# Last chunk of a mixture-of-experts kernel: loads split over two queues, one block summed by ScalarE and GpSimd, one store moved ahead of the loads

## The chip, the cores and the metric

The kernel runs on one core of a Trainium2 chip. The metric is the device time of one execution in microseconds (us). Engines are named as in the profile: PE (TensorE matmul), PEld (its weight load), DVE (VectorE), ACT (ScalarE), POOL (GpSimd), SP (SyncE); SPq and POOLq are the instruction queues of SP and POOL.

## What is computed

The input is `x` with 64 graphs of 128 nodes and 128 features, float32. A graph-attention layer is added to it, then a mixture of 16 experts, of which each token uses its best two. The part that the change touches is the last line of this cut reference: the weighted sum of two expert results into each token.

```python
x = x + gnn(layernorm(x), adj, W, a)            # elu(softmax(masked leaky_relu) @ Wh)
h = layernorm(x)
logits = h @ gate_w + gate_b                    # 16 experts
top_probs, top_idx = top_k(softmax(logits), 2)  # renormalised to sum 1
hidden = silu(h @ w1[e]) * (h @ w2[e])          # for each chosen expert e
expert_out = hidden @ w3[e]
x = x + sum over the two choices of top_prob * expert_out
```

## The kernel before

All 64 blocks of 128 tokens stay in SBUF in `x_all`. After the attention layer each token's row is scattered by POOL into a DRAM buffer sorted by expert (`dispatched_rows`). Then 143 tiles of 128 rows (`TILES`) run through a software pipeline over PE, ACT and DVE. For each tile SP loads the rows, PE does the two layers, ACT copies the result `y` out of PSUM (line 974), and POOL scatters its rows back by token into a second DRAM buffer, `expert_results` (line 547), which raises the semaphore `y_out[n % U]` once it has landed.

The results are added to `x_all` in nine chunks, with ends at blocks 8, 16, 24, 32, 40, 48, 56, 60 and 64 (`ENDS`). Chunk 8, the last, has four blocks, 60 to 63. For a chunk `c`, SP's `load_results(c)` (lines 476 to 481) first waits until the scatters of the tiles that the chunk can need have landed (`wait_results`, line 471), then until the chunk three before has been summed (its space in `res` is used again), and issues one DMA for each piece (line 480). Chunks 0 to 7 have two pieces each; chunk 8 has four of one block, 128 KB each, and each has a semaphore of its own (`tail_in`).

DVE's `add_result(c, i)` (lines 1324 to 1340) does one block and one of the two choices `k`: one instruction at line 1334, `x_all = res * gate + x_all`, 128x128. A piece is done with `k` = 0 for its blocks and then `k` = 1, with a wait on `first_added` between them. The end of a chunk raises `sum_done`; in chunk 8 the end of piece 1 raises it too. SP's `store(c)` (lines 485 to 489) waits on `sum_done` and writes the chunk's blocks to `out`; chunk 8 is written in two halves of two blocks.

SP's instruction stream is one list in program order, and a wait holds all that stands behind it. After the last tile's rows it reads: load 6, store 5, load 7, store 6, load 8, store 7, store 8 (two halves), then a wait until all stores have landed. POOL's stream ends with the scatter of tile 142, ACT's with the copy of its `y`.

Of the kernel before, what the change touches and what calls it, by code (L numbers as in the profile page):

```python
# [25 lines left out]
ALU = mybir.AluOpType  # L26
# [9 lines left out]
def gnn_moe_kernel(nc, x, adj, gnn_w, gnn_a, gate_w, gate_b, w1, w2, w3, out):  # L36
# [7 lines left out]
    K = 2  # L44
# [46 lines left out]
    with ctx:  # L91
# [3 lines left out]
        def sem(name):  # L95
            return ctx.enter_context(nc.semaphore(name))
# [212 lines left out]
        y_copied = sem("y_copied")  # L309

        first_added = sem("first_added")
        sum_done = sem("sum_done")

        def wait(eng, s, value):
# [25 lines left out]
        def tiles(body, first):  # L340

            for n in range(first, TILES + W3_BEHIND):
                body(n)
# [30 lines left out]

        def piece_in(c, i):
            return (tail_in[i], 16) if c == CHUNKS - 1 else (res_in[c % RES][i], c // RES * 16 + 16)

        def pieces(c):

            n = blocks(c) // (4 if c == CHUNKS - 1 else 2)  # L380
            return [(b, b + n) for b in range(0, blocks(c), n)]
# [12 lines left out]
        @block.sync  # L394
        def _(sp):
            x_v = x.rearrange("b n f -> n b f")
            adj_v = adj.rearrange("b n m -> n b m")

            def load_x(g):
                wait(sp, x_in[g % A], g // A * 16)  # L400
                sp.dma_start(group(x_all, g),
                             x_v[:, g * Q:(g + 1) * Q, :]).then_inc(x_in[g % A], 16)

            def load_adj(g):
                wait(sp, mask_done, g - A + 1)
                sp.dma_start(adj_s[:, g % A, :].rearrange("p (q m) -> p q m", q=Q),
                             adj_v[:, g * Q:(g + 1) * Q, :]).then_inc(adj_in[g % A], 16)

            def load_w12(e):
                wait(sp, w12_centred, e - S + 1)  # L410
                for k, w in enumerate((w1, w2)):
                    sp.dma_start(w12_raw[:, e % S, k * H:(k + 1) * H], w[e, :, :]).then_inc(w12_in[e % S], 16)

            def load_w3(e):
                sp.dma_start(w3s[:, e * (2 * D):(e + 1) * (2 * D)].rearrange("p (c d) -> p c d", c=2),
                             w3[e, :, :].rearrange("(c p) d -> p c d", c=2)).then_inc(w3_in, 16)

            load_x(0)
            sp.dma_start(gw[:, :], gnn_w).then_inc(gnn_in, 16)
            sp.dma_start(a_col[:, :], gnn_a.rearrange("(k f) o -> f (k o)", k=2),  # L420
                         allow_slow_non_contiguous=True).then_inc(gnn_in, 16)
            load_adj(0)
            load_x(1)
            load_adj(1)
            load_x(2)
            load_adj(2)
            load_x(3)
            load_adj(3)
            sp.dma_start(gate_ws[:, :], gate_w).then_inc(gate_in, 16)
            sp.dma_start(bias_row[:, :], gate_b.rearrange("(a e) -> a e", a=1)).then_inc(gate_in, 16)  # L430

            assert E == GROUPS
            for g in range(A, 2 * A):
                load_x(g)
            for e in range(S):
                load_w12(e)
            for g in range(A, GROUPS):
                load_adj(g)
                do(load_x, g + A)
                if g - 10 >= S:  # L440
                    load_w12(g - 10)
                load_w3(g - A)
            for e in range(GROUPS - 10, E):
                load_w12(e)
            for e in range(E - A, E):
                load_w3(e)


            sp.wait_ge(pool_const, 1)
            sp.wait_ge(dve_const, 1)  # L450
            sp.dma_start(rows_dram[E * REGION:E * REGION + P, :], zero_rows[:, :]).then_inc(filled, 16)

            def load_rows(n):
                if n == EARLY_TILES:
                    sp.wait_ge(table_done, 1)
                first = sp.value_load(table_at(early_r, table_r, n), min_val=0, max_val=E * REGION)  # L456
                if n == 0:
                    for k in range(K):
                        sp.wait_ge(early_sent[k], 16 * Q * EARLY_GROUPS)
                if n == EARLY_TILES:  # L460
                    sp.wait_ge(filled, 16 * (E + 1))
                    for k in range(K):
                        sp.wait_ge(late_sent[k], 16 * Q * (GROUPS - EARLY_GROUPS))
                wait(sp, hid_done, n - V + 1)
                sp.dma_start(rows_at(n, 0, ROW), rows_dram[bass.ds(first, P), :]).then_inc(rows_in[n % V], 16)  # L465

            res_v = result_dram.rearrange("(n b k) d -> n b k d", k=K, n=N)

            def wait_results(first, last):
                for n in range(max(first, last - U + 1), last + 1):  # L470
                    sp.wait_ge(y_out[n % U], (n // U + 1) * 16)

            def results_need(c):
                return min(last_tile_of(max(c, EARLY)), TILES - 1)

            def load_results(c):
                wait_results(0 if c == 0 else results_need(c - 1) + 1, results_need(c))
                wait(sp, sum_done, c - RES + 1)
                for i, (b, end) in enumerate(pieces(c)):
                    sp.dma_start(res[:, c % RES, b:end, :, :], res_v[:, STARTS[c] + b:STARTS[c] + end, :, :])\  # L480
                        .then_inc(piece_in(c, i)[0], 16)

            out_v = out.rearrange("b n f -> n b f")

            def store(c):
                ends = (STARTS[c], STARTS[c] + blocks(c) // 2, ENDS[c]) if c == CHUNKS - 1 else (STARTS[c], ENDS[c])
                for i, (b, end) in enumerate(zip(ends, ends[1:])):
                    sp.wait_ge(sum_done, c + 1 + i)
                    sp.dma_start(out_v[:, b:end, :], x_all[:, b:end, 0:D]).then_inc(out_done, 16)

            sp.wait_ge(early_done, 1)
            for n in range(TILES):
                load_rows(n)
                if n == FILL_AT:
                    fill_up(sp, 0, E // 2)
                    fill_up(sp, E // 2, E)
                for c in range(CHUNKS):
                    if RES_AT[c] == n:
                        load_results(c)
                    if STORE_AT[c] == n:  # L500
                        store(c)
            for c in range(6, CHUNKS):
                load_results(c)
                store(c - 1)
            store(CHUNKS - 1)
            sp.wait_ge(out_done, 16 * (CHUNKS + 1))

        @block.gpsimd
        def _(pool):
# [35 lines left out]
            for n in range(TILES):  # L545
                pool.wait_ge(y_copied, n + 1)
                nc.gpsimd.indirect_dma_start(  # L547
                    out=result_dram, out_offset=bass.IndirectOffsetOnAxis(
                        ap=dest[:, n:n + 1].bitcast(U32), axis=0),
                    in_=y_at(n), in_offset=None, bounds_check=NOWHERE - 1, oob_is_err=False,  # L550
                ).then_inc(y_out[n % U], 16)

        @block.tensor
        def _(pe):
# [313 lines left out]
        def _(act):  # L868
# [231 lines left out]
            tile(0)  # L1100
            tile(1)
            tiles(tile, 2)

        @block.vector
        def _(dve):
# [217 lines left out]
            def add_result(c, i):  # L1323
                part, j = divmod(i, K * blocks(c) // len(pieces(c)))
                first, end = pieces(c)[part]
                k, j = divmod(j, end - first)
                b = first + j
                if j == 0 and k == 0:
                    dve.wait_ge(*piece_in(c, part))
                if j == 0 and k == 1:  # L1330
                    dve.wait_ge(first_added, c * 2 + part + 1)
                at = STARTS[c] + b
                xb = x_all[:, at, 0:D]
                added = nc.vector.scalar_tensor_tensor(xb, res[:, c % RES, b, k, :], gate[:, k, at:at + 1], xb,  # L1334
                                                       ALU.mult, ALU.add)
                if b == end - 1:
                    if k == 0:
                        added.then_inc(first_added, 1)
                    elif part == len(pieces(c)) - 1 or (c == CHUNKS - 1 and part == 1):
                        added.then_inc(sum_done, 1)  # L1340

            def tile(step):
# [350 lines left out]
            for c in range(CHUNKS):  # L1693
                if ADD_AT[c] >= TILES + W3_BEHIND:
                    for i in range(K * blocks(c)):
                        add_result(c, i)


_INS = ["x", "adj", "L0_gnn_W", "L0_gnn_a", "L0_ffn_gate_w", "L0_ffn_gate_b", "L0_ffn_w1", "L0_ffn_w2", "L0_ffn_w3"]
# [18 lines left out]
```

## Time and profile before

| | us |
|---|---|
| median of 3 runs | 388.75 |
| lowest and highest | 388.5, 388.81 |
| the profiled execution | 388.17 |
| its span, first to last instruction | 386.4 |
| PE busy | 353.0 (91%) |
| DVE busy | 319.4 (83%) |
| POOL busy | 265.7 (69%) |
| ACT busy | 264.3 (68%) |

The busy shares are means over the whole span. The change lies in the last 18 us of it, in which PE does nothing after its last tile, so the views that matter are those of that stretch: the chain of work that ended last, and the timelines of SP, POOL and DVE.

### The profile page before, as it was taken

To read this page: it belongs to the slowest core of one execution; us is meant where nothing else is said; L and a number is where in the kernel's file an instruction comes from. 1 tells how busy PE (TensorE), PEld (TensorE's weight loads), DVE (VectorE), ACT (ScalarE), POOL (GpSimd) and SP (SyncE) were. 2 spreads that over 40 slices of the span, in tenths; PEclk is the share of its full clock that TensorE was granted. 3 is DMA by queue.
4 is the path that set the end of the run, shared out by engine and by line. 5 is a ranking of instruction groups with operands and counts; after the bars stand their busy time and mean duration, and the time that the engine had idled before them with its cause. 6 is when DMAs were issued, how large, how long until landed. Compare 5 with 4: busy or idle time off the path is not lost.

```text
span 386.4 us, 11335 instructions
## 1 busy us (share of the span) xinstructions
PE 353.0 (91%) x2518; PEld 293.9 (76%) x2518; DVE 319.4 (83%) x1584; ACT 264.3 (68%) x842; POOL 265.7 (69%) x286
## 2 busy tenths in 40 slices
PE   6899999999999878899999999999999999999920
PEld 2687877788777755687888888888888888888810
DVE  4999999999998974797777777777766988888882
ACT  2599989999899774455555555555567777778710
POOL 2005777777777777777777777777777777777771
PEclk9999999999999998999999999999999999999975
DMA  7971463553222355455434433333378285655853
GB/s 214 304 211 58 124 186 121 161 157 110 78 84 84 106 160 126 111 137 133 113 99 111 113 105 98 99 96 105 93 226 296 78 249 162 175 184 155 271 172 109
DMA packets 69425, 55.80 MB, mean 144 GB/s; under 512 B 9288, under 2 KB 63184, under 8 KB 69362
## 3 DMA queue, kind: packets, MB, share of 16 engines
q1 hardware_dynamic: 60690, 38.09, 36.8%
q0 software_dynamic: 8672, 17.00, 13.0%
q8 instruction: 24, 0.39, 0.5%
q14 instruction: 39, 0.32, 0.3%
HBM read 32.73 MB, written 23.29 MB: 145 GB/s over the span
## 4 chain that ended last, share of the span: by engine, by line
PE 51%; SPq 3%; issue 3%; DVE 3%; DMA 2%; ACT 2%; POOL 1%; POOLq 0%; DVEq 0%; ACTq 0%
PE bank L752 23%; PE bank L721 15%; PE bank L743 7%; PE bank L733 4%; SPq L390 2%; POOL expert_results L547 1%; DMA rows<-dispatched_rows 1%; DVE x_all L1334 1%; SPq L465 1%; DMA expert_results<-y,dest 1%; DMA work<-expert_results 1%; SPq L456 1%; PE bank L657 1%; ACT L1090 0%; DVE work L1226 0%
## 5 line engine op out<-in xcount | busy, mean ns | idle before, releaser
L536 POOL DMA_INDIRECT dispatched_rows<-x_all,pos x128 | 123.5, 965 | 68.0 <-issue 37.8
L547 POOL DMA_INDIRECT expert_results<-y,dest x143 | 140.2, 980 | 43.6 <-issue 34.1
L752 PE MATMUL bank<-w_split,xT_hi 128*128 x286 | 126.0, 440 | 0.3 <-DVE xT_lo L1367 0.3
L960 ACT ACTIVATE silu<-bank,rows 128x256 f32<-128x256 f32 x143 | 67.8, 474 | 73.4 <-PE bank L752 73.4
L1347 DVE SCALAR_TENSOR_TENSOR hid<-bank,rows,silu 128x256 f32<-128x256 f32 x143 | 69.1, 483 | 43.0 <-ACT silu L960 36.0
L721 PE MATMUL bank<-w3s,hidT 128*128 x572 | 88.8, 278 | 1.2 <-DVE end_i L1562 1.1
L721 PEld LDWEIGHTS bank<-w3s,hidT 128*128 128x128 f32 x572 | 75.1, 191 | 15.9 <-issue 4.1
L752 PEld LDWEIGHTS bank<-w_split,xT_hi 128*128 128x128 f32 x286 | 54.6, 191 | 7.2 <-issue 0.5
L752 PE MATMUL bank<-w_split,xT_lo 128*128 x143 | 57.2, 400 | 0.0
L743 PE MATMUL bank<-ident,hid 128*128 128x128 f32 x286 | 54.7, 273 | 0.0
L1334 DVE SCALAR_TENSOR_TENSOR x_all<-work,gate,x_all 128x128 f32<-128x128 f32 x128 | 38.6, 347 | 6.0 <-DMA work<-expert_results 5.6
L974 ACT ACTIVATE y<-bank 128x128 f32<-128x128 f32 x143 | 39.7, 277 | 5.3 <-PE bank L721 3.8
L1367 DVE TENSOR_TENSOR xT_lo<-bank,xT_hi 128x128 fp32r<-128x128 f32 x143 | 40.3, 282 | 0.8 <-ACT xT_hi L969 0.8
L733 PE MATMUL bank<-ident,rows 128*128 128x128 f32 x143 | 39.5, 276 | 0.6 <-DMA rows<-dispatched_rows 0.6
L969 ACT ACTIVATE xT_hi<-bank 128x128 fp32r<-128x128 f32 x143 | 38.4, 269 | 2.2 <-PE bank L733 2.0
L743 PEld LDWEIGHTS bank<-ident,hid 128*128 128x128 f32 x286 | 36.1, 143 | 0.6 <-DVE hid L1347 0.5
L1363 DVE COPY hidT<-bank 128x256 f32<-128x256 f32 x86 | 36.0, 418 | 0.7 <-PE bank L743 0.6
L752 PEld LDWEIGHTS bank<-w_split,xT_lo 128*128 128x128 f32 x143 | 27.8, 194 | 0.0
L733 PEld LDWEIGHTS bank<-ident,rows 128*128 128x128 f32 x143 | 20.3, 142 | 8.4 <-DMA rows<-dispatched_rows 1.5
L921 ACT ACTIVATE work<-work,neg_max 128x128 f32<-128x128 f32 x64 | 24.8, 400 | 0.2 <-DVE neg_max L1207 0.2
L1357 DVE SCALAR_TENSOR_TENSOR dest<-rows,expert_of 128x1 int32<-128x1 f32 x110 | 23.3, 212 | 0.0
L981 ACT ACTIVATE hidT<-bank 128x256 f32<-128x256 f32 x57 | 22.0, 385 | 0.1
(157 smaller groups left out, 608.7 us busy)
## 6 DMA issues: line engine op xcount, KB each, us to landing
rows<-dispatched_rows SPq DMA_DIRECT2D x143, 65.5 KB
work<-expert_results SPq DMA_DIRECT2D x14, 512.0 KB, 4.2
x_all<-in_x SPq DMA_DIRECT2D x16, 256.0 KB, 4.5
work<-in_adj SPq DMA_DIRECT2D x16, 256.0 KB, 4.3
w_raw<-in_L_ffn_w SPq DMA_DIRECT2D x32, 128.0 KB, 3.1
out<-x_all SPq DMA_DIRECT2D x7, 512.0 KB
expert_results<-y,dest POOLq DMA_INDIRECT x143, 2.3
w3s<-in_L_ffn_w SPq DMA_DIRECT2D x16, 128.0 KB
```

The source lines that it names most:

```text
L536: nc.gpsimd.indirect_dma_start(out=rows_dram, out_offset=bass.IndirectOffsetOnAxis(ap=pos[:, g, k, q:q + 1].bitcast(U32), axis=0), in_=x_a ...
L547: nc.gpsimd.indirect_dma_start(out=result_dram, out_offset=bass.IndirectOffsetOnAxis(ap=dest[:, n:n + 1].bitcast(U32), axis=0), in_=y_at(n ...
L721: last = nc.tensor.matmul(y_ps[n % 2][:, 0:D], hidT[:, n % R, c * P:(c + 1) * P], w[:, c * D:(c + 1) * D], start=(c == 0), stop=(c == 1))
L733: nc.tensor.transpose(xT_ps[n % 2][:, 0:P], rows_at(n, 0, D), ident[:, :]).then_inc(xT_done, 1)
L743: last = nc.tensor.transpose(gT_ps[n % 2][:, c * P:(c + 1) * P], hid[:, n % 2, c * P:(c + 1) * P], ident[:, :])
L752: last = nc.tensor.matmul(mlp_ps[n % 2][:, :], rows_part[:, n % 2, :], w[:, w_part:w_part + 2 * H], start=(k == 0), stop=(k == 2))
L960: nc.scalar.activation(silu[:, n % 2, :], mlp_ps[n % 2][:, 0:H], ACT.Silu, scale=rows_at(n, RSTD, RSTD + 1)).then_inc(silu_done, 1)
L969: nc.scalar.activation(xT_hi[:, n % 2, :], xT_ps[n % 2][:, 0:P], ACT.Copy).then_inc(xT_hi_done, 1)
L974: nc.scalar.activation(y_at(n), y_ps[n % 2][:, 0:D], ACT.Copy).then_inc(y_copied, 1)
L1334: added = nc.vector.scalar_tensor_tensor(xb, res[:, c % RES, b, k, :], gate[:, k, at:at + 1], xb, ALU.mult, ALU.add)
L1347: nc.vector.scalar_tensor_tensor(hid[:, n % 2, :], mlp_ps[n % 2][:, H:2 * H], rows_at(n, RSTD, RSTD + 1), silu[:, n % 2, :], ALU.mult, ALU ...
L1367: nc.vector.tensor_tensor(xT_lo[:, n % 2, :], xT_ps[n % 2][:, 0:P], xT_hi[:, n % 2, :].bitcast(F32), ALU.subtract).then_inc(xT_lo_done, 1)
```

## The change

SP issues only pieces 0 and 2 of chunk 8. Pieces 1 and 3 are issued from ACT's queue, behind waits of ACT's own on the last 36 scatters (one for each `y_out` semaphore) and on `sum_done`. Piece 1 (block 61) is no longer summed by DVE: ACT multiplies its two halves by the gates in place, and POOL adds them to `x_all` one after the other. DVE skips that block, so it does 6 instructions at line 1334 for chunk 8 in place of 8. The first half store of chunk 8 now waits on DVE's part 0 and on both of POOL's adds (`pool_added`); that wait is written ahead of both halves. In SP's list, store 7 comes ahead of load 8.

```diff
+        def load_piece(eng, c, i):
+            res_v = result_dram.rearrange("(n b k) d -> n b k d", k=K, n=N)
+            b, end = pieces(c)[i]
+            eng.dma_start(res[:, c % RES, b:end, :, :], res_v[:, STARTS[c] + b:STARTS[c] + end, :, :])\
+                .then_inc(piece_in(c, i)[0], 16)
+
+        def wait_results(eng, first, last):
+            for n in range(max(first, last - U + 1), last + 1):
+                eng.wait_ge(y_out[n % U], (n // U + 1) * 16)
...
             def load_results(c):
-                wait_results(0 if c == 0 else results_need(c - 1) + 1, results_need(c))
+                wait_results(sp, 0 if c == 0 else results_need(c - 1) + 1, results_need(c))
                 wait(sp, sum_done, c - RES + 1)
-                for i, (b, end) in enumerate(pieces(c)):
-                    sp.dma_start(res[:, c % RES, b:end, :, :], res_v[:, STARTS[c] + b:STARTS[c] + end, :, :])\
-                        .then_inc(piece_in(c, i)[0], 16)
+                for i in ((0, 2) if c == CHUNKS - 1 else (0, 1)):
+                    load_piece(sp, c, i)
...
                     sp.wait_ge(sum_done, c + 1 + i)
+                    if c == CHUNKS - 1:
+                        sp.wait_ge(pool_added, K)
                     sp.dma_start(out_v[:, b:end, :], x_all[:, b:end, 0:D]).then_inc(out_done, 16)
...
-            for c in range(6, CHUNKS):
-                load_results(c)
-                store(c - 1)
-            store(CHUNKS - 1)
+            load_results(6)
+            store(5)
+            load_results(7)
+            store(6)
+            store(7)
+            load_results(8)
+            store(8)
...
+            c = CHUNKS - 1
+            xb = x_all[:, STARTS[c] + 1, 0:D]
+            for k in range(K):
+                pool.wait_ge(scaled, k + 1)
+                wait(pool, pool_added, k)
+                nc.gpsimd.tensor_tensor(xb, xb, res[:, c % RES, 1, k, :], ALU.add).then_inc(pool_added, 1)
...
+            wait_results(act, 0, TILES - 1)
+            act.wait_ge(sum_done, CHUNKS - RES)
+            for i in (1, 3):
+                load_piece(act, CHUNKS - 1, i)
+            c = CHUNKS - 1
+            at = STARTS[c] + 1
+            act.wait_ge(gate_done, 1)
+            act.wait_ge(piece_in(c, 1)[0], 16)
+            for k in range(K):
+                r = res[:, c % RES, 1, k, :]
+                nc.scalar.activation(r, r, ACT.Copy, scale=gate[:, k, at:at + 1]).then_inc(scaled, 1)
...
-                    dve.wait_ge(first_added, c * 2 + part + 1)
+                    dve.wait_ge(first_added, c * 2 + part + (1 if part == 0 or c < CHUNKS - 1 else 0))
...
-                    elif part == len(pieces(c)) - 1 or (c == CHUNKS - 1 and part == 1):
+                    elif part == len(pieces(c)) - 1 or (c == CHUNKS - 1 and part == 0):
                         added.then_inc(sum_done, 1)
...
                     for i in range(K * blocks(c)):
-                        add_result(c, i)
+                        if c < CHUNKS - 1 or i // K != 1:
+                            add_result(c, i)
```

## Rows read from the trace of the kernel before

**Rows 1.** The chain that ended last, its end in order of time: start us, us, what.

```profile
367.74 0.29 ACT y L974
...
368.08 0.95 POOL expert_results L547
...
377.16 2.10 DMA expert_results<-y,dest
...
379.40 2.04 DMA work<-expert_results
...
381.46 0.36 DVE x_all L1334
...
381.85 0.63 DVE x_all L1334 x2
...
383.81 0.35 DVE x_all L1334
```

**Rows 2.** Timeline of SP's queue, 379 us to the end: start us, us, instruction.

```profile
379.40 0.32 SPq L480 DMA_DIRECT2D work<-expert_results  x1
...
380.72 0.43 SPq L480 DMA_DIRECT2D work<-expert_results  x1
...
381.19 0.43 SPq L489 DMA_DIRECT2D out<-x_all  x1
...
382.88 0.39 SPq L489 DMA_DIRECT2D out<-x_all  x1
...
384.19 0.37 SPq L489 DMA_DIRECT2D out<-x_all  x1
```

**Rows 3.** Waits of SP's queue from 380 us on: total, times, longest, us.

```profile
SPq L91 <- DMA out<-x_all: 1.5, 1, 1.5
```

**Rows 4.** Timeline of DVE, 367 us to the end.

```profile
367.54 8.36 DVE L1334 SCALAR_TENSOR_TENSOR x_all<-work,gate,x_all 128x128 f32<-128x128 f32 x28
381.46 2.69 DVE L1334 SCALAR_TENSOR_TENSOR x_all<-work,gate,x_all 128x128 f32<-128x128 f32 x8 [5.57 <-DMA work<-expert_results]
```

**Rows 5.** Line 480, its last four issues singly: issue ns; time to landing.

```profile
DMA to landing us min/median/max: 2.0/2.0/2.0
...
L480 SPq DMA_DIRECT2D work<-expert_results x1: 427/427/427, 379.8 to 379.8; - x1
...
L480 SPq DMA_DIRECT2D work<-expert_results x1: 432/432/432, 380.2 to 380.2; - x1
...
DMA to landing us min/median/max: 2.2/2.2/2.2
...
DMA to landing us min/median/max: 2.5/2.5/2.5
```

**Rows 6.** Stretches: length; busy us (instructions) by engine; PEclk, DMA share, GB/s.

```profile
376.30:378.30 2.00, 0.00 (x0) 0.00 (x0) 0.00 (x0) 0.00 (x0) 1.52 (x2) 0.50 0.02 0
...
380.60:381.40 0.80, 0.00 (x0) 0.00 (x0) 0.00 (x0) 0.00 (x0) 0.00 (x0) 0.50 0.84 257
...
382.20:383.40 1.20, 0.00 (x0) 0.00 (x0) 1.13 (x5) 0.00 (x0) 0.00 (x0) 0.50 0.93 291
```

**Rows 7.** ACT's groups by shape, 300 us to the end: busy us, mean ns.

```profile
L960 ACT ACTIVATE silu<-bank,rows 128x256 f32<-128x256 f32 x45 | 21.3, 474 | 14.3 <-PE bank L752 14.3
L981 ACT ACTIVATE hidT<-bank 128x256 f32<-128x256 f32 x47 | 18.1, 385 | 0.1
L974 ACT ACTIVATE y<-bank 128x128 f32<-128x128 f32 x48 | 13.3, 277 | 1.6 <-PE bank L721 1.3
```

**Rows 8.** Timeline of ACT, its last instruction.

```profile
369.43 0.28 ACT L974 ACTIVATE y<-bank 128x128 f32<-128x128 f32 x1 [0.43 <-PE bank L721]
```

**Rows 9.** POOL's groups by shape, whole span: busy us, mean ns, idle before, releaser.

```profile
L547 POOL DMA_INDIRECT expert_results<-y,dest x143 | 140.2, 980 | 43.6 <-issue 34.1 <-ACT y L974 9.4
...
L515 POOL TENSOR_SCALAR_AFFINE_SELECT ident<-ident 128x128 f32<-128x128 f32 x1 | 0.3, 284 | 0.2 <-POOL before L513 0.2
```

**Rows 10.** Line 1334 over the whole span: duration ns least, median, most.

```profile
L1334 DVE SCALAR_TENSOR_TENSOR x_all<-work,gate,x_all x128: 335/346/417, 297.2 to 383.8; 128x128 f32<-128x128 f32 x128
```

More of the change, by code:

```diff
@@ L311, in gnn_moe_kernel @@
         first_added = sem("first_added")
+        pool_added = sem("pool_added")
+        scaled = sem("scaled")
         sum_done = sem("sum_done")
@@ L465, in load_rows @@
                 sp.dma_start(rows_at(n, 0, ROW), rows_dram[bass.ds(first, P), :]).then_inc(rows_in[n % V], 16)
[L467 to L471, printed above, removed]
             def results_need(c):
```

## The prediction

> **What bounds the kernel now.** The chain that ended last comes first, read from its end, since the whole change lies behind the last tile. There the reader is to see five links in a row with nothing beside them: POOL's last scatter is issued at 377.16 and lands after 2.10 us; SP, which waited for it, issues the first load of chunk 8 at 379.40; that load lands after 2.04 us; DVE starts at 381.46 and adds to 384.16, when the last instruction (383.81, 0.35 us) ends [rows 1]. The timeline of SP adds the last link: the second half store is issued at 384.19, 0.03 us after DVE's end [rows 2], and SP then waits 1.5 us for it to land [rows 3]. From 384.19 to the end of the span, 386.4, is 2.2 us, which no edit touches. Only what brings the issue at 384.19 forward shortens the kernel, and I call that time the mark. Everything before 379.26, when the last scatter lands, is out of reach: POOL's scatters come before POOL's new work in its program order, and ACT's and DVE's tile work is unchanged.
>
> Then the views that say what could bound it instead. The eight adds of chunk 8 take 2.69 us without a gap, and DVE was idle for 5.57 us before them, waiting for the first load [rows 4]. The single issues of line 480 show the four loads going out 0.32 to 0.43 us apart and landing 2.0, 2.2, 2.2 and 2.5 us after issue [rows 5], so at 381.44, 381.97, 382.44 and 383.22 (the starts are 379.40, 379.77, 380.24 and 380.72; the first and the last stand in [rows 2], the middle two, rounded, in [rows 5], whose 2.2 us holds for both). The busy shares of the stretches show the DMA engines at 0.84 at 257 GB/s while SP alone issues the loads [rows 6].
>
> **The change part by part.** *Store 7 moved ahead.* It removes SP's issue at 381.19 (0.43 us) [rows 2] from behind the loads. That issue is over at 381.62, long before SP needs to issue the first half store at 382.88, so it is no term of the chain. In its new place its `sum_done` wait opens at 375.90, when DVE's 28 adds end (367.54 + 8.36) [rows 4], and load 8 behind it on SP's queue can't start before 379.26; the margin is 3.3 us against an issue of 0.43 us. Its 256 KB then move in a stretch in which the DMA engines are busy for a share of 0.02 [rows 6]. What it takes off the tail is its data: from 382.20 to 383.40 the engines stand at 0.93 [rows 6], and the fourth load, 2.5 us to landing against 2.2, seems to share with it. Up to 0.3 us for that load; nothing on its own, since DVE reached that piece later than it landed.
>
> *DVE does 6 adds, not 8.* A middle piece costs DVE 0.63 + 0.03 us [rows 1]. If the data were there, DVE would end at 381.46 + 0.36 + 0.03 + 2 x 0.66 + 0.35 = 383.52, that is 0.64 us earlier (384.16 - 383.52). But DVE now reaches piece 2 at about 382.13 (the first piece's last add pipelined with it, 0.28 us after 381.85), and piece 3 at 382.79, and by the old landings they come at 382.44 and 383.22. So the loads become part of the chain.
>
> *Half of the loads from ACT.* SP's four issues in a row become two and two. ACT's last work, a y copy, ends at 369.43 + 0.28 = 369.71 [rows 8]; its 36 waits stand in the idle stretch up to 379.26, and only the last of them opens then, so ACT should issue at about 379.40, as SP does. Bounds: if the two queues' issues run one after the other, the landings are the old ones with 0 to 0.3 us off the last: 382.44 for piece 2, 382.92 to 383.22 for piece 3. DVE then does piece 2's first add to 382.81, its second from 382.84, piece 3's first from 383.11 (0.27 later, pipelined) or 383.24, and ends at 383.84 to 383.97. If they run beside each other, all four move at once: 512 KB at 257 / 0.84 = 306 GB/s is 1.71 us against 2.04 us at 257 GB/s, so the last lands some 0.33 us earlier than an undisturbed fourth at 382.92, at 382.6; but piece 0 now shares the engines with piece 1 and lands between 381.44 and 381.97, say 381.67, which pushes DVE's start by 0.23 us. DVE then ends at 381.69 + 0.36 + 0.03 + 0.35 (piece 0's second add), waits for piece 2 to 382.6, and needs 0.35 + 0.03 + 0.63 + 0.03 + 0.35 = 1.39 us from there at most: 383.99; with piece 2 at 382.44 it is 383.83. Both ends meet at about 383.88, so DVE gives back 0.28 us, and the two prices of the issue hardly matter.
>
> The Trainium skill, "DMA: Bandwidth & Descriptors", section "Issuing engines are not separate DMA queues", says that transfers issued by different engines end up on the same 16 DMA engines and mix, so that a second issuer saves issue time alone. It speaks against this part; by it the end is 383.88, without sharing it would be 383.52, and the row with the share of 0.84 sides with it.
>
> *Piece 1 by ACT and POOL.* It lands between 381.67 and 381.97; I take 381.90. ACT: a copy of 128x128 takes 0.277 us, and at 128x256 the instruction with a scale from memory takes 474 ns against 385 without, 0.09 us more [rows 7], so one scaling is estimated at 0.37 us: done at 382.30. The second runs on behind it and is done before POOL needs it. POOL starts 0.05 us after ACT's end in the one handover that the trace shows (368.03 to 368.08) [rows 1], or 0.24 us after its own write [rows 9]. No row shows POOL adding two tensors. The nearest, a pass over 128x128 float32 with one input, takes 0.284 us [rows 9]: that is the lower bound, twice that for two inputs (0.57) the likely upper one, and the scatter's 0.98 us [rows 9] the far one. I take 0.43, midway and nearest to the one-input row. Sum: 382.35 + 0.43 + 0.15 (the wait on its own first add) + 0.43 = 383.36; with the bounds, 382.35 + 0.28 + 0.05 + 0.28 = 382.96 to 382.54 + 0.57 + 0.24 + 0.57 = 383.92.
>
> *The wait on POOL in SP's queue.* Behind it stand both half stores. The first goes out at 383.38, takes 0.39 us [rows 2], and SP is free at 383.80; the second needs DVE's 383.88. So the mark is 383.90 against 384.19: 0.29 us off. That its data now follows the first half's at once costs little: the halves are 0.5 us apart, about what 128 KB takes at 257 GB/s.
>
> **The rivals.** *POOL is the new bound (slower).* The mark equals the later of DVE's end and POOL's end plus 0.43 us (store issue and gaps). From 382.30 on, two adds with their gaps may take 1.46 us, 0.73 each, before the mark is back at 384.19. At the scatter's price, 0.98 us with 0.30 us (43.6 / 143) before each [rows 9], POOL ends at 384.86 and the mark is 385.30: 1.1 us slower, 389.85. For it: the add has no row, and POOL has run nothing but scatters since the first microseconds. Against: its plain passes took 0.2 to 0.3 us.
>
> *DVE and POOL hold each other up.* Both work in SBUF at once on two inputs each. If an add on POOL and one on DVE can't run together, each of POOL's two adds pushes DVE's chain by up to its 0.43 us, and POOL waits up to 0.35 us for the DVE add before it. DVE then ends at 383.88 + 0.86 = 384.74 at worst, about 384.45 where a gap of DVE's takes part of it: the mark is 0.3 to 0.55 us later than before, 389.05 to 389.3. Against: line 1334 took 335 to 417 ns in all 128 cases [rows 10], most of them beside POOL's scatters; but a scatter is no arithmetic, so this is weak. The Trainium skill, "SBUF — State Buffer", section "Who interferes with whom", has this rule: a DVE instruction with two SBUF inputs contends with a GpSimd instruction that reads SBUF, and the second waits for the whole of the first. No run here shows it yet.
>
> *The full gain.* Loads land early enough that DVE never waits, and POOL is near its lower bound: the mark is 383.52 + 0.03, 0.64 us off, 388.1.
>
> *The split does nothing.* If ACT issues late by more than 0.5 us (no row shows a DMA issue on ACT), piece 1 and with it POOL's end move by as much, and the gain is gone: 388.75.
>
> **How the numbers follow.** The span goes from 386.4 to 386.1. The profiled execution took 388.17, 1.77 us around its span, and 0.58 us less than the median of the runs; the same step off the median gives 388.75 - 0.29 = 388.46, predicted as 388.45. Chances: forecast 0.45 (388.2 to 388.7), DVE and POOL in each other's way 0.25, POOL as the bound 0.12, the full gain 0.08, no effect 0.10. The range reaches from the full gain with the runs' own spread (388.1 - 0.1) to 389.4, which holds the mutual hold-up and leaves out most of the slow POOL: 388.0 to 389.4. About 0.2%, 0.78 us, is what a measurement of this kernel can tell from no change. Even the full gain, 0.64 us, stays within it, so faster by more has 0.06; slower by more needs POOL at over 1.1 us an add or an add of both rivals: 0.12; the same 0.82.
>
> **What would show it.** Right: the loads of pieces 1 and 3 on ACT's queue from about 379.4 after the landing of the last scatter (counted here from 379.26); six adds on DVE with a short idle before piece 2, released by the load; POOL's two adds over by about 383.4; the second half store issued some 0.3 us earlier, its 2.2 us to the end unchanged. Wrong: adds at line 1334 of over 0.42 us, or POOL's adds that begin only when one of DVE's ends (the hold-up); SP waiting on POOL and not on DVE ahead of its last two issues (POOL the bound); piece 0 landing later than 2.3 us after its issue (more sharing than I took). If the time moves by more than 0.8 us either way and POOL's adds are short, the cause lies ahead of 379.26, and the argument that nothing there is touched is what failed.

## The result: 2.7 us slower, and where the span ends now

| | before | changed |
|---|---|---|
| median of 6 runs, us | 389.04 | 391.75 |
| lowest and highest | 388.5, 389.72 | 390.99, 392.31 |
| ratio, 95% interval | | 1.0072, 1.0057 to 1.0087 |
| profiled execution, its span | 388.17, 386.4 | 391.7, 390.0 |

The prediction was 388.45, range 388.0 to 389.4: no change that can be measured. The kernel is slower by 2.7 us, outside the range.

The chain of the changed kernel that ended last (start us, us, what), to be read against [rows 1]:

```profile
377.53 2.33 DMA expert_results<-y,dest
...
380.00 2.61 DMA work<-expert_results
...
382.64 0.36 DVE x_all L1362
...
383.02 0.91 DVE x_all L1362 x2
...
384.78 0.35 DVE x_all L1362
```

The links are the same as before, and DVE ends at 385.13 (384.78 + 0.35). The first load takes 2.61 us to land, not 2.04, and the first pair of adds 0.91 us, not 0.63. But from 385.13 to the end of the span are 4.87 us, where before had 2.24 (384.16 to 386.4). That is the main loss, and it lies behind the last link of the view that the prediction started from. The waits of SP's queue from 385 us on (total, times, longest, us), against [rows 3], show it:

```profile
SPq L91 <- PEq L91: 2.7, 1, 2.7
SPq L91 <- DMA out<-x_all: 1.5, 1, 1.5
```

The store lands in 1.5 us as before. Then SP waits 2.7 us at the closing barrier. The same wait in the kernel before:

```profile
SPq L91 <- PEq L91: 0.2, 1, 0.2
```

Line 91 stands for the closing instructions of the block, which no line of the kernel writes: each engine ends with a DRAIN and meets the others at a barrier. These instructions in the kernel before (count, duration in ns, first and last start in us):

```profile
L91 POOLq DRAIN  x1: 12958/12958/12958, 370.6 to 370.6; - x1
...
L91 SPq DRAIN  x1: 7/7/7, 386.2 to 386.2; - x1
```

and in the changed kernel:

```profile
L91 POOLq DRAIN  x1: 5835/5835/5835, 383.9 to 383.9; - x1
...
L91 SPq DRAIN  x1: 7/7/7, 387.2 to 387.2; - x1
```

POOL's last instruction before (start us, us):

```profile
377.16 0.97 POOL L547 DMA_INDIRECT expert_results<-y,dest  x1 [0.30 <-issue]
```

and its last two in the changed kernel:

```profile
383.37 0.96 POOL L568 TENSOR_TENSOR x_all<-x_all,work 128x128 f32<-128x128 f32 x2 [4.87 <-ACT work L1130]
```

The DRAIN stands in POOL's queue, which runs ahead of POOL, so it begins early and what counts is its end. Before: 370.6 + 12.96 = 383.6, some 5.4 us after the last scatter's end on POOL (377.16 + 0.97 = 378.13), and 2.6 us ahead of SP's own DRAIN. Changed: 383.9 + 5.84 = 389.7, again 5.4 us after POOL's last instruction, the second add, which ends at 384.33; now SP stands at 387.2 and waits for it. So the added instruction on POOL did not lengthen the DRAIN. It moved POOL's last instruction 6 us later, and the DRAIN's 5.4 us came out from under the stores.

The profiled spans differ by 3.6 us, the medians by 2.7: 0.37 (the last scatter is issued at 377.53, not 377.16), 0.23 (it lands after 2.33 us, not 2.10), 0.57 (the first load), -0.20 (DVE, 2.52 us from landing to end, not 2.72), 2.63 (behind DVE's end). The 0.37 is within what single profiles differ by: in e9 the last scatter is issued at 376.97, in e11 at 378.69. The part that hangs on the tail's own work is the middle three, 0.60 in all.

### The profile page after: what moved, and what is told of

The parts are those of the page before. It is cut to its first block, busy times and chain, and to the rows that moved or that the text cites. A ratio compares the mean times of both kernels' runs of the same rounds, so it can differ in the third digit from the quotient of the medians.

```text
span 390.0 us, 11359 instructions
## 1 busy us (share of the span) xinstructions
PE 353.6 (91%) x2518; PEld 294.0 (75%) x2518; DVE 318.9 (82%) x1582; ACT 264.7 (68%) x844; POOL 266.7 (68%) x288
## 4 chain that ended last, share of the span: by engine, by line
PE 49%; SPq 8%; issue 3%; DMA 3%; POOL 1%; DVE 1%; ACT 0%; POOLq 0%
PE bank L769 22%; PE bank L738 15%; PE bank L760 7%; PE bank L750 4%; SPq L468 3%; SPq L477 2%; SPq L402 2%; DMA rows<-dispatched_rows 1%; POOL expert_results L557 1%; PE bank L674 1%; DMA work<-expert_results 1%; DVE x_all L1362 1%; DMA expert_results<-y,dest 1%; SPq L427 0%; SPq L399 0%
```

## The experiments

The theories: *drain* (POOL's closing DRAIN sets the end), *tail* (the loss is in the loads and adds) and *upstream* (it was made before the last scatter). Ratios are to the kernel before on the same chip, with 95% intervals.

**e1: only the store moved.**

```diff
-            for c in range(6, CHUNKS):
-                load_results(c)
-                store(c - 1)
-            store(CHUNKS - 1)
...
+            store(6)
+            store(7)
+            load_results(8)
+            store(8)
```

> Store 7 stands ahead of load 8 on SP's queue; nothing else is changed. Drain theory (the end of the changed kernel is set by GpSimd's closing DRAIN, which takes 5.4 us after GpSimd's last instruction): no change, within 0.3 us of before, since GpSimd's last instruction is still the last scatter. Tail theory (the loss lies in the work after the last scatter: loads that land 0.6 us later from two queues, VectorE and GpSimd in each other's way): no change either, at most 0.3 us faster. Upstream theory (the loss was made before the last scatter): no change.

Ratio 0.9999 (0.9984 to 1.0014). The fourth load landed after 2.2 us, not 2.5, as the prediction had it, and that was worth nothing.

**e2: only the loads split.** The changed kernel with the old order of the stores and no sum on ACT and POOL.

```diff
-                for i, (b, end) in enumerate(pieces(c)):
...
+                for i in ((0, 2) if c == CHUNKS - 1 else (0, 1)):
+                    load_piece(sp, c, i)
...
+            wait_results(act, 0, TILES - 1)
+            act.wait_ge(sum_done, CHUNKS - RES)
+            for i in (1, 3):
+                load_piece(act, CHUNKS - 1, i)
```

> Pieces 1 and 3 of the last chunk are loaded from ScalarE's queue; VectorE sums all four blocks and the store stands where it stood. Drain theory: GpSimd is not touched, so what is left is the late landing: 0.3 to 0.7 us slower than before, not 2.7. Tail theory: most of the 2.7 us is here, 1.5 to 2.7 us slower. Upstream theory: slower by about 0.4 us if ScalarE's added waits are the cause.

Ratio 1.0006 (0.9993 to 1.0019), 0.2 us. The first load landed after 2.38 us (2.04 before). No sign of 2.7 us.

**e3: only the sum on ACT and POOL.** All loads on SP, stores in the old order.

```diff
-                        add_result(c, i)
+                        if c < CHUNKS - 1 or i // K != 1:
+                            add_result(c, i)
...
+                nc.scalar.activation(r, r, ACT.Copy, scale=gate[:, k, at:at + 1]).then_inc(scaled, 1)
...
+                nc.gpsimd.tensor_tensor(xb, xb, res[:, c % RES, 1, k, :], ALU.add).then_inc(pool_added, 1)
```

> All loads on SP as before, store where it stood; block 61 is scaled by ScalarE and added by GpSimd. Drain theory: the second load lands at 381.97 on before's clock, two scalings and two adds with handovers end near 383.5, the DRAIN ends 5.4 us later at 388.9, so the span is 2.5 us over before's 386.4: 2.0 to 2.9 us slower. Tail theory without the drain: VectorE does two adds fewer and is held up by 0.4 us, so no change or 0.2 us faster.

Ratio 1.0078 (1.0049 to 1.0106), 3.0 us. The whole loss comes with the sum alone.

**e4: the changed kernel without POOL's closing DRAIN.**

```diff
-        block = ctx.enter_context(nc.Block())
+        block = ctx.enter_context(nc.Block(no_gpsimd_drain=True))
```

> The changed kernel with the block's closing GpSimd DRAIN left out (the other engines still drain and meet at the closing barrier; SP's wait on all stores is unchanged). Drain theory: the end falls back to the landing of the last store, 387.05 plus 0.2 us on the changed kernel's clock, so 2.4 to 2.8 us faster than the changed kernel and 0 to 0.9 us slower than before. Tail and upstream theories: the time stays 2.7 us over before.

Ratio 1.0022 (1.001 to 1.0034); 389.67 us beside 391.75 for the changed kernel. POOL's closing DRAIN is gone from the trace and SP waits 0.2 us at the barrier again. That is 2.1 us of the loss, where 2.4 to 2.8 were expected. The other 0.8 us are still there, so the drain theory holds for most of it and not for all.

**e5: the kernel before without that DRAIN.** The same edit.

> The kernel before with the block's closing GpSimd DRAIN left out. Drain theory: GpSimd's last instruction ends at 378.1, so its DRAIN was over at 383.5, 2.7 us ahead of the landing of the last store: no change, within 0.3 us of before. Rival (the DRAIN costs something wherever it stands, by what it does to the DMA engines or the closing barrier): 1 us or more faster.

Ratio 1.0002 (0.9991 to 1.0012). Where POOL is done early the DRAIN costs nothing.

**e7 and e8: one late instruction on POOL, in the kernel before.** Nothing reads its result.

```diff
+            pool.wait_ge(tail_in[0], 16)           # e7;  e8: pool.wait_ge(sum_done, CHUNKS + 1)
+            nc.gpsimd.memset(tick[:, :], 0.0)      # 128x1
```

> The kernel before with one more GpSimd instruction at its end: a memset of one unused column, after the first load of chunk 8 has landed (381.46 on before's clock). No result depends on it. Drain theory: it ends near 381.7, the DRAIN 5.4 us later at 387.1, so the span ends near 387.3: 0.9 us slower. Rival (the two adds themselves, or their use of SBUF, made the 2.7 us): no change.

> The same memset, but after VectorE has summed the first half of chunk 8 (382.86 on before's clock). Drain theory: 1.4 us later than with the first load, so the span ends near 388.7: 2.3 us slower than before. Rival (the adds themselves): no change.

e7, the timeline of POOL and the closing DRAIN:

```profile
382.50 0.10 POOL L555 MEMSET tick<- 128x1 f32 x1 [3.43 <-DMA work<-expert_results]
```

```profile
L91 POOLq DRAIN  x1: 5498/5498/5498, 382.5 to 382.5; - x1
```

e8, the timeline of POOL and SP's waits:

```profile
384.22 0.10 POOL L555 MEMSET tick<- 128x1 f32 x1 [6.13 <-DVE x_all L1338]
```

```profile
SPq L91 <- PEq L91: 3.7, 1, 3.7
```

The DRAIN takes 5.5 us from the memset's start in both, and SP waits for it, 0.9 us in e7 and 3.7 in e8. A memset of 0.10 us costs 0.8 us in e7 (ratio 1.002, 1.0008 to 1.0032) and 3.6 us in e8 (1.0092, 1.0071 to 1.0112; two runs). The expectation of e8 named the wrong event: with nine chunks the count it waited for is that of the second half of chunk 8, not the first, so the memset came at 384.22 and not near 382.9. For that start the theory gives 384.2 + 5.5 + 0.2 = 389.9 for the span, and 389.9 was measured. So neither adds nor their data are needed: the time of POOL's last instruction alone sets this part of the loss.

**e6: the changed kernel without the sum.** Loads split, store moved, DVE adds all four blocks.

> The changed kernel without the sum on ScalarE and GpSimd: loads split over the two queues, store 7 ahead of load 8, VectorE sums all four blocks. Drain theory: the DRAIN is hidden again; what the late landing from two queues costs (0.3 to 0.6 us) is left: 389.1 to 389.6. If what is left of e4_after_no_drain over before (0.8 us) comes from the sum, this one stands nearer to before than e4 does; if it comes from the loads, as far.

Ratio 1.0019 (1.001 to 1.0029), 0.7 us with no sum in it. The first load landed after 2.62 us. So the split loads alone can cost as much as is left in e4; in e2, with the store in its old place, they cost 0.2, and the intervals of the two overlap.

In e4 the rest comes by another path. POOL's adds and the last two stores in e4 (start us, us):

```profile
383.71 1.24 POOL L568 TENSOR_TENSOR x_all<-x_all,work 128x128 f32<-128x128 f32 x2 [4.88 <-ACT work L1130]
...
385.02 0.90 SPq L496 DMA_DIRECT2D out<-x_all  x2
```

DVE, with two adds fewer, ends 4.74 us after the first load's issue (380.35 to 385.09), as early as before (379.40 to 384.16, 4.76). But POOL ends at 384.95, the first half store goes out at 385.02, and the second behind it at 385.5, 0.4 us after DVE's end; before it went out 0.03 us after. In e4 POOL's sum sets the mark. It is the split that makes it late, since e12 below, which is e4 with all loads on SP, is back at before's time.

**e9 and e10: why the first load is late.** In e9 all four loads come from ACT's queue; in e10 ACT's queue has also loaded half of chunk 7 before.

```diff
-            for i in (1, 3):
+            for i in (0, 1, 2, 3):                  # e9, and none on SP
...
+            load_piece(act, CHUNKS - 2, 1)          # e10, ahead of the waits for chunk 8
```

> As e6_all_but_sum, but all four loads of chunk 8 are issued from ScalarE's queue and none from SP's. Sharing theory (the first piece lands 0.5 us later because a second piece moves beside it): alone on one queue it lands 2.0 to 2.1 us after issue, as on SP. First-use theory (a queue that has carried nothing in this kernel starts late): 2.6 us or more.

> As e6_all_but_sum, but ScalarE's queue also loads the second piece of chunk 7, some 9 us earlier, so that it is not used for the first time in chunk 8. First-use theory: the first piece of chunk 8 lands 2.0 to 2.2 us after issue and the time falls by 0.4 us against e6, to about before's. Sharing theory: still 2.6 us and 0.7 us over before.

The times to landing of the loads of chunk 8, e9:

```profile
DMA to landing us min/median/max: 2.1/2.3/2.5
```

and e10:

```profile
DMA to landing us min/median/max: 2.6/2.8/3.1
```

A queue never used before is as quick as SP's: 2.10 us, and the time is before's (ratio 1.0, 0.999 to 1.001). A used one beside SP's is as late as an unused one, 2.62 us. First use is not the cause. The time of e10 (1.0009, 0.9998 to 1.0019) lies between before's and e6's and settles nothing; the landings do.

**e14: ACT's loads 1.0 us later.** SP loads pieces 0 and 1, ACT pieces 2 and 3 behind two copies. The cut shows ACT's part against e6.

```diff
+            for i in range(2):
+                nc.scalar.activation(silu[:, 0, :], silu[:, 1, :], ACT.Copy).then_inc(scaled, 1)
+                act.wait_ge(scaled, i + 1)
...
-            for i in (1, 3):
+            for i in (2, 3):
```

> As e6_all_but_sum, but SP loads pieces 0 and 1, and ScalarE issues pieces 2 and 3 only after two copies of 128x256 in a row (about 0.8 us later), on a buffer that nothing reads any more. If two queues are slow because their first loads start together, piece 0 lands 2.0 to 2.2 us after issue again and the span is within 0.4 us of before's. If a second queue in use slows the first one in any case, piece 0 still lands after 2.4 us or more.

The loads went out at 380.38 on SP and 381.39 on ACT; to landing:

```profile
DMA to landing us min/median/max: 2.1/2.2/2.3
```

The first piece lands after 2.09 us again, and the one run took 389.23 us, as did the one of before beside it. So it is not the second queue as such that is slow; starts 0.04 us apart are, and starts 1.0 us apart are not. What lies between was not run, and this is one run, in which SP also had pieces 0 and 1 in place of 0 and 2. What the engines do then is seen in the busy shares of the 0.8 us that begin 0.7 us after the first issue (length, five engines, PEclk, DMA share, GB/s). Before:

```profile
380.10:380.90 0.80, 0.00 (x0) 0.00 (x0) 0.00 (x0) 0.00 (x0) 0.00 (x0) 0.50 0.55 155
```

Changed:

```profile
380.70:381.50 0.80, 0.00 (x0) 0.00 (x0) 0.00 (x0) 0.00 (x0) 0.00 (x0) 0.50 0.52 45
381.50:382.30 0.80, 0.00 (x0) 0.00 (x0) 0.00 (x0) 0.00 (x0) 0.00 (x0) 0.50 0.96 316
```

The DMA engines are as busy and move less than a third (45 GB/s beside 155). After that they are quicker than before, so the last piece is not late: 380.41 + 3.1 = 383.5, 3.5 us after the first issue, the same as e1 with one queue. What the first packets wait for no view shows; it stays open.

**e11: POOL beside DVE.** One run. In the kernel before, when the first load has landed, POOL does four adds and four memsets on buffers that nothing reads.

```diff
+            pool.wait_ge(tail_in[0], 16)
+            for i in range(4):
+                nc.gpsimd.tensor_tensor(hidT[:, i, 0:D], y[:, 0, :], y[:, 1, :], ALU.add)
+            for i in range(4):
+                nc.gpsimd.memset(hidT[:, i, D:2 * D], 0.0)
```

> The kernel before; when the first load of chunk 8 has landed, GpSimd does four adds of two 128x128 tiles and then four memsets of 128x128, on buffers that nothing reads any more, beside VectorE's eight adds. Shared-reading theory (a GpSimd instruction that reads SBUF and a VectorE instruction with two SBUF inputs hold each other up): VectorE's adds beside the GpSimd adds take 0.5 to 0.6 us in place of 0.35, or the GpSimd adds 0.6 in place of 0.41; beside the memsets both are at their usual length. Without it: eight VectorE adds in 2.7 us as before. The end of the span: GpSimd's last memset plus 5.4 us, about 389.5, as the drain theory has it.

Timeline of POOL in e11:

```profile
383.16 2.00 POOL L555 TENSOR_TENSOR hidT<-y 128x128 f32<-128x128 f32 x4 [3.50 <-DMA work<-expert_results]
385.10 0.63 POOL L557 MEMSET hidT<- 128x128 f32 x4
```

and DVE's adds in its chain:

```profile
383.50 0.90 DVE x_all L1340 x2
...
384.42 0.90 DVE x_all L1340 x2
...
385.34 0.63 DVE x_all L1340 x2
```

Beside POOL's adds a pair takes 0.90 us, the pair that starts beside its memsets 0.63, as before [rows 1]. Each POOL add costs DVE about 0.14 us here (0.54 over four), and itself takes 0.50 us in place of 0.41. The span, 391.4, is POOL's end at 385.73 plus 5.4 us of DRAIN and the barrier; the expectation of 389.5 had the same sum with the first load at 381.46, as before, where here it landed at 383.08, and with shorter adds.

**e12: the sum without the DRAIN and without the split.** All loads on SP, store moved, no closing DRAIN on POOL.

> The changed kernel with all four loads of chunk 8 back on SP's queue and without the closing GpSimd DRAIN: what is left is the store moved ahead and block 61 summed by ScalarE and GpSimd. Drain theory with late loads as the rest: no slower than before, 0 to 0.3 us faster, 388.4 to 388.7 where before is 388.7. If the sum itself costs time (adds of 0.5 to 0.6 us in turn with VectorE's): 0.2 to 0.5 us slower than before.

Ratio 1.0005 (0.9995 to 1.0015). With both costs gone, taking two of eight adds off DVE is worth nothing: DVE ends 4.76 us after the first load's issue (379.34 to 384.10), to the hundredth what before has (379.40 to 384.16). Its last four adds:

```profile
382.39 1.71 DVE L1358 SCALAR_TENSOR_TENSOR x_all<-work,gate,x_all 128x128 f32<-128x128 f32 x4 [0.19 <-DMA work<-expert_results]
```

DVE waits 0.19 us for piece 2, which comes no earlier. Then four adds take 1.71 us, one of them 578 ns beside POOL's adds; in e3, where none of DVE's took over 380 ns, they take 1.42. So the hold-up takes more of the gain than the wait for data. No version that was run beats the kernel before.

**e13: DRAINs inside the kernel.** One before POOL has issued any DMA (line 529), one between its dispatch scatters and its result scatters (line 546).

```diff
+            nc.gpsimd.drain()      # after the iotas
...
+            nc.gpsimd.drain()      # after the last dispatch scatter
```

> The kernel before with two more DRAINs on GpSimd: one at 2.9 us, before it has issued any DMA, one between its last dispatch scatter and its first result scatter. Fixed-price theory (a GpSimd DRAIN takes 5.4 us whatever came before): both take about 5.4 us after the instruction ahead of them. DMA theory (the price comes from the indirect DMAs that GpSimd has issued): the first takes under 0.5 us, the second about 5.4. The time: 0 to 5 us over before, by what GpSimd's scatters have in hand in the middle.

The two DRAINs (duration ns, start us):

```profile
L529 POOLq DRAIN  x1: 1127/1127/1127, 1.8 to 1.8; - x1
...
L546 POOLq DRAIN  x1: 22062/22062/22062, 179.5 to 179.5; - x1
```

and the POOL instructions on both sides of the second:

```profile
193.65 0.95 POOL L537 DMA_INDIRECT dispatched_rows<-x_all,pos  x1 [0.30 <-issue]
202.35 0.98 POOL L550 DMA_INDIRECT expert_results<-y,dest  x1 [7.74 <-issue]
```

The first ends at 2.9, 0.1 us after the last iota (2.73 + 0.13). The second ends at 201.6, 7.0 us after the last dispatch scatter (194.60). It was expected near 5.4. As far as one run shows, the price is that of a DRAIN behind indirect DMAs, not of any DRAIN on POOL; what it does in that time no view shows. In e8 the last scatter was over on POOL 6 us before the memset and all results had long landed, and the DRAIN still took 5.4 us: it is not a wait for data under way. The run took 395.95 us beside 389.23, more than the 0 to 5 us expected: POOL's scatters stay some 7 us late to the end, since they follow each other every 1.28 us and never catch up.

## Why the prediction was wrong, step by step

- **"From 384.19 to the end of the span is 2.2 us, which no edit touches."** This step failed. The stretch took 4.87 us (385.13 to 390.0). It holds the landing of the last store and the closing barrier, and the barrier waits for the latest engine, POOL's DRAIN included. That DRAIN stood in the trace of before, ending at 383.6, with 2.6 us of cover. New work on POOL after 378.13 had to be charged for that cover. The chain view could not show it: it ends with DVE's last add even in the changed kernel, where the DRAIN ends last. The rival that came nearest, *POOL is the new bound*, had the right engine and, for the changed kernel, the wrong place: it let POOL act through the first half store alone, and only if its adds were long. They took 0.41 us each, where 0.43 was taken. With the DRAIN gone, in e4, POOL did act through that store.
- **Half of the loads from ACT.** ACT issued at 380.04, 0.04 us after SP, as forecast. What was mis-sized is the first piece: 0.23 us later was taken, from 306 GB/s shared by two; 0.57 us was measured (0.58 in e6), and the engines moved 45 GB/s at first and not 306. The last piece came 3.5 us after the first issue, where 3.2 to 3.8 were forecast (382.6 to 383.22, less 379.40). The Trainium skill, "DMA: Bandwidth & Descriptors", section "Issuing engines are not separate DMA queues", has a second issuer save issue time; here it cost 0.7 us (e6; 0.2 in e2), and the measurement decides.
- **DVE does six adds.** The forecast kept 0.28 us of this gain. In the changed kernel DVE took 0.20 us less from the first landing to its end, and the first landing came 0.57 later. In e12, without the split, nothing is left either.
- **DVE and POOL hold each other up.** Given 0.25 and in the changed kernel true: two of DVE's six adds took 587 and 518 ns, beside POOL adds of 410 ns. In e4 it fell out the other way. DVE's and POOL's adds in the changed kernel (ns least, median, most):

```profile
L1362 DVE SCALAR_TENSOR_TENSOR x_all<-work,gate,x_all x6: 341/352/587, 382.6 to 384.8; 128x128 f32<-128x128 f32 x6
...
L568 POOL TENSOR_TENSOR x_all<-x_all,work x2: 409/410/410, 383.4 to 383.9; 128x128 f32<-128x128 f32 x2
```

and in e4:

```profile
L1362 DVE SCALAR_TENSOR_TENSOR x_all<-work,gate,x_all x6: 341/352/383, 383.0 to 384.7; 128x128 f32<-128x128 f32 x6
...
L568 POOL TENSOR_TENSOR x_all<-x_all,work x2: 537/546/556, 383.7 to 384.4; 128x128 f32<-128x128 f32 x2
```

  In one DVE is long and POOL short, in the other the reverse. The worst case of the prediction, 0.86 us on DVE, did not come: about 0.4 us (0.24 on the first long add, 0.17 on the second). The Trainium skill, "SBUF — State Buffer", section "Who interferes with whom", says that a DVE instruction with two SBUF inputs contends with a GpSimd instruction that reads SBUF and not with one that only writes it; e11 agrees, 0.90 us a pair beside adds and 0.63 beside memsets. That the second waits for the whole of the first, as the prediction took from there, e11 does not bear out: POOL's four adds, 1.64 us alone, were over in 2.00 us, while DVE did more than four adds, some 1.3 us alone, so the two ran in part together.
- **Store 7 moved.** Worth nothing, as forecast (e1). The claim that its data meet idle DMA engines [rows 6] holds only while DVE's adds end as early as in before's profile: in the changed kernel they ended at 377.29 and the store went out at 377.32, and the last scatter took 2.33 us to land where 2.10 was usual. In e4 and e14 it went out at 377.65 and 377.68, and the scatter took 2.35 and 2.66. In e1, e6, e9 and e12 the store went out by 376.40 and the scatter took 2.1.
- **The sign test at the end of the prediction** pointed to a cause ahead of 379.26 if POOL's adds were short. It lay behind 385.13. A list of what would show a forecast wrong should end with the closing instructions.

## What to carry to other kernels

Before giving late work to an engine that has been idle at the end, read when that engine's closing DRAIN ends: its distance to the end of the span is all the cover that new work has. On GpSimd behind indirect DMAs, the DRAIN's 5.4 us count here from the end of the new work. Price an added instruction by the latest engine at the barrier, not by its own length. Two queues that start loads at the same moment can delay the first piece (here by up to 0.58 us); if a consumer waits for that piece, let one queue go first.

## What the runs showed of the hardware that was not expected

- GpSimd's DRAIN takes 5.4 us after its last instruction once it has issued indirect DMAs, whether that instruction is a scatter, an add or a memset of 0.10 us; behind the 128 dispatch scatters it took 7.0 us, and before any DMA 0.1 us (e13, one run).
- Two queues that begin loads within 0.04 us of each other land the first after 2.60 to 2.62 us (2.38 in e2), one queue alone, SP's or ACT's, after 2.04 to 2.14 us; with 1.0 us between them 2.09 us (e14, one run).
- Add on GpSimd, 128x128 float32 with both inputs in SBUF: 0.41 us, up to 0.56 beside VectorE's adds. A scaling on ScalarE with the scale in memory: 0.69 us for two.
